# A graph layer on one core: products into spare PSUM columns around a row's end, and the split of the last block's column sums between TensorE and VectorE

**Trace summary.** The page is one execution under the profiler, slowest core; times in us unless marked ns, Lnnn a source line. Parts: engine busy times, 40 slices in busy tenths (PEclk is TensorE's granted clock), DMA queues, the critical chain, the costliest instruction groups (busy, mean ns, idle before and its releaser), DMA issues.

```text
span 815.9 us, 11697 instructions
## 1 busy us (share of the span) xinstructions
PE 604.1 (74%) x4836; PEld 467.6 (57%) x4836; DVE 527.1 (65%) x552; ACT 135.5 (17%) x181; POOL 65.6 (8%) x62
## 2 busy tenths in 40 slices
PE   0344556465656769797778896979898989999893
PEld 0233344253545657585657585858676666788661
DVE  1783874446465869898979889899999950100213
ACT  3704934342322020101010000000000000000102
POOL 0122010000000000100000101010100011111300
PEclk9999566868695959797969696989897989999997
DMA  9999999999999999999999999999999999999994
GB/s 370 422 419 420 421 420 420 422 418 420 403 423 414 420 412 415 412 417 415 419 391 422 371 415 367 414 415 408 420 420 421 418 419 421 420 419 422 420 419 164
DMA packets 50564, 332.31 MB, mean 407 GB/s; under 512 B 5456, under 2 KB 5712, under 8 KB 14416
## 3 DMA queue, kind: packets, MB, share of 16 engines
q1 hardware_dynamic: 50224, 331.37, 98.7%
q10 hardware_dynamic: 288, 0.20, 0.1%
HBM read 329.45 MB, written 2.10 MB: 406 GB/s over the span
## 4 chain that ended last, share of the span: by engine, by line
issue 32%; PE 25%; DVE 24%; DMA 14%; POOL 3%; ACT 1%; DVEq 0%; ACTq 0%; POOLq 0%; SPq 0%
PE acc L518 23%; DVE racc L670 19%; DMA tiles<-adjt_dram 13%; POOL tiles L467 2%; DMA tiles<-consts_dram 1%; PE dps L536 1%; POOL dinv L471 1%; DVE rs L682 1%; PE dps L545 1%; POOL y L475 1%; DVE tiles L710 1%; DVE tiles L701 1%; DVE tiles L703 0%; DVE rs L677 0%; PE acc L563 0%
## 5 line engine op out<-in xcount | busy, mean ns | idle before, releaser
L518 PE MATMUL acc<-tiles,y 128*64 128x256 f32 x4096 | 491.7, 400 | 40.9 <-POOL y L475 20.6
L670 DVE TENSOR_TENSOR racc<-racc,tiles 128x1024 f32<-128x1024 f32 x340 | 418.0, 1229 | 58.2 <-DMA tiles<-adjt_dram 37.5
L518 PEld LDWEIGHTS acc<-tiles,y 128*64 128x64 f32 x4096 | 356.3, 145 | 156.8 <-issue 49.5
L627 ACT ACTIVATE tiles<-tiles 128x2048 f32<-128x2048 f32 (+3 forms) x68 | 105.5, 1553 | 246.2 <-DMA tiles<-adj_dram 246.2
L530 PE MATMUL dps<-cst,tiles 128*128 128x1 f32 x256 | 49.9, 325 | 74.7 <-DMA tiles<-adjt_dram 74.7
L530 PEld LDWEIGHTS dps<-cst,tiles 128*128 128x128 f32 x256 | 48.8, 293 | 81.4 <-DMA tiles<-adjt_dram 81.4
L730 DVE TENSOR_TENSOR tiles<-acc,rs 128x256 f32<-128x256 f32 x16 | 6.7, 417 | 111.7 <-PE acc L518 111.7
L471 POOL TENSOR_TENSOR dinv<-deg,power 128x4 f32<-128x4 f32 x16 | 20.7, 1296 | 546.7 <-DVE deg L691 352.0
L536 PE MATMUL dps<-cst,rs 128*128 128x1 f32 x128 | 29.8, 354 | 26.5 <-DVE rs L682 26.5
L665 DVE TENSOR_TENSOR racc<-tiles 128x1024 f32<-128x1024 f32 x16 | 19.6, 1227 | 40.2 <-DMA tiles<-adjt_dram 39.6
L536 PEld LDWEIGHTS dps<-cst,rs 128*128 128x128 f32 x128 | 28.5, 328 | 27.7 <-DVE rs L682 27.7
(11 more groups left out here) (41 smaller groups left out, 150.2 us busy)
## 6 DMA issues: line engine op xcount, KB each, us to landing
tiles<-adjt_dram SPq DMA_DIRECT2D x239, 1024.0 KB, 15.5
tiles<-adj_dram SPq DMA_DIRECT2D x45, 1024.0 KB, 17.7
tiles<-adjt_dram SPq DMA_DIRECT2D x34, 512.0 KB, 16.0
tiles<-adj_dram SPq DMA_DIRECT2D x12, 768.0 KB, 15.1
tiles<-xn_dram SPq DMA_DIRECT2D x1, 2048.0 KB, 8.1
tiles<-xt_dram SPq DMA_DIRECT2D x2, 1024.0 KB, 17.6
out_dram<-tiles SPq DMA_DIRECT2D x4, 256.0 KB, 2.6
out_dram<-tiles SPq DMA_DIRECT2D x2, 512.0 KB, 2.7
```

Of the source, the lines that this page charges most:

```text
L518: mm = nc.tensor.matmul(row[F * h:F * (h + 1), :], y[:, RB * u["c"] + k, :], tile(ld)[:, k, HALF * h:HALF * (h + 1)], start=opens and k == ...
L627: last = nc.scalar.activation(piece(ld)[:, r], piece(ld)[:, r], ACT.Copy, accum_out=farpart[:, g % 2, k + r, at:at + 1])
L670: nc.vector.tensor_tensor(racc[:], racc[:], tile(ld)[:, 2 * a:2 * a + 2], ALU.add).then_inc(summed, 1)
```

**Starting point.**

| | before |
|---|---|
| median of 3 runs | 816.93 us (816.64 to 818.3) |
| the profiled execution's own time | 817.73 us |
| its span | 815.9 us |
| TensorE, busy share of the span | 604.1 us (74%) |
| VectorE | 527.1 us (65%) |
| ScalarE | 135.5 us (17%) |
| GpSimd | 65.6 us (8%) |
| data moved | 332.31 MB, mean 407 GB/s |
| mean granted clock of TensorE | 0.861 |

**Reference program.**

```python
def reference(x, adj, W, b, gamma, beta):          # x 8192x64, adj 8192x8192, float32
    h = jnp.maximum(_layernorm(x, axis=-1), 0.0)
    A = adj.at[idx, idx].add(1.0)
    d = jax.lax.rsqrt(A.sum(axis=1))
    X = h @ W + b
    out = (d[:, None] * A * d[None, :]) @ X
    mean, var = out.mean(axis=0), out.var(axis=0)
    out = (out - mean) * jax.lax.rsqrt(var + 1e-5) * gamma + beta
    return x + leaky_relu(out, 0.01)
```

**Modification.** TensorE sums the first three of the four 128-row pieces of a row's last block (before: two), and VectorE adds one (before: two). `half_sum` becomes `last_sums`, with a wait for the second transfer ahead of the third piece. A new function `keep_clock` issues products of `y` by `y` into columns that nobody reads: 256 to 511 of the bank `acc[6]` (which rows 12 and 13 use later) or of `dps`. In rows 3 to 11 there are 14, 8 or 3 of them ahead of the row's sums where the planner sees TensorE idle for more than three, two or one loads, started when the load so many places ahead of the closing one has landed; in rows 3 and later, two between the sums and the degrees; and in rows 3 to 11 six behind the degrees where the planner sees TensorE idle for over 2 us. The planner has new durations for these, which also changes the order and slots that it comes to.

```diff
@@ -100,7 +100,7 @@
                 step = new_step("tile", g, c, t)
                 nth += 1
                 step["block"] = nth
-                adds += 1 if nth == 1 else 2
+                adds += 1 if nth in (1, blocks) else 2
                 step["load"]["summed"] = adds
                 if nth == blocks:
                     step["load"]["split"] = g
@@ -123,8 +123,10 @@
     return steps
 
 
-LOAD, TURN, FIRST, ADD, CLOSE, FOLD, PIECE = 2.49, 2.6, 1.25, 2.5, 1.5, 0.75, 2.1
-PRODUCT, COLD, PART, DEGREE, SCALE = 1.97, 3.6, 2.9, 1.5, 2.8
+LOAD, TURN, FIRST, ADD, CLOSE, FOLD, PIECE = 2.49, 2.6, 1.25, 2.5, 0.8, 0.75, 2.1
+PRODUCT, COLD, SCALE = 1.97, 3.6, 2.8
+PART, PART_END, DEGREE = {True: 2.2, False: 3.6}, {True: 1.1, False: 1.9}, {True: 1.1, False: 1.9}
+CLOCK, CLOCK_ROWS = {3: 14, 2: 8, 1: 3}, range(3, 12)
 
 
 def make_plan(steps):
@@ -135,7 +137,7 @@
     for s in (*X_SLOTS, SCRATCH_SLOT):
         free_at[s] = 80.0
     occupant = {}
-    waiting, y_at, begun, parts_done = [], {}, set(), set()
+    waiting, y_at, begun, parts_done, warm = [], {}, set(), set(), {}
     now = dict(pe=0.0, dve=15.0, act=15.0, load=6.0)
 
     def row_of(u):
@@ -163,11 +165,15 @@
                     start, u = max(start, r), d
         waiting.remove(u)
         pe_order.append(u)
+        u["from"] = start
         if u["kind"] == "part":
-            now["pe"] = start + PART
+            idle = start - now["pe"] if u["g"] in CLOCK_ROWS else 0
+            u["ahead"] = max((n for n in CLOCK if idle > LOAD * n), default=0)
+            warm[u["g"]] = u["g"] >= CLOCK_ROWS[0]
+            now["pe"] = max(start + PART[warm[u["g"]]], u["landed"] + PART_END[warm[u["g"]]])
             parts_done.add(u["g"])
         elif u["kind"] == "deg":
-            now["pe"] = start + DEGREE
+            now["pe"] = start + DEGREE[warm[u["g"]]]
             y_at[u["g"]] = now["pe"] + SCALE
             if far_pieces(u["g"]):
                 now["dve"] = max(now["dve"], now["pe"] + 0.3)
@@ -240,7 +246,7 @@
             if step["closes_row"]:
                 g, at = step["g"], now["dve"]
                 half_landed = ld["land"] - LOAD / 2
-                waiting.append(dict(kind="part", g=g, seq=-2, ready=lambda at=half_landed: at))
+                waiting.append(dict(kind="part", g=g, seq=-2, landed=ld["land"], ready=lambda at=half_landed: at))
                 waiting.append(dict(kind="deg", g=g, seq=-1, ready=lambda g=g, at=at: at if g in parts_done else None))
         elif step["kind"] == "again":
             ld["sum_end"] = ld["land"]
@@ -248,6 +254,9 @@
     while waiting:
         assert pe_step(float("inf"))
     assert len(products) == G * G
+    for u, after in zip(pe_order, pe_order[1:]):
+        if u["kind"] == "deg":
+            u["idle"] = u["g"] in CLOCK_ROWS and after["from"] - u["from"] - DEGREE[True] > 2.0
     return products, pe_order, reserved
 
 
@@ -520,12 +529,21 @@
                                               start=opens and k == 0, stop=end and k == RB - 1)
                 mm.then_inc(used, 1)
 
-            def half_sum(g):
+            def keep_clock(n, into, alone):
+
+                for i in range(n):
+                    h = i % 2
+                    nc.tensor.matmul(into[F * h:F * (h + 1), HALF:2 * HALF], y[:, 0, :],
+                                     y[:, 0:RB, :].rearrange("p r f -> p (r f)"), start=alone, stop=alone)
+
+            def last_sums(g):
                 ld = closing_load[g]
                 wait_load(pe, ld)
                 if g >= 1:
                     pe.wait_ge(deg_ready, g)
-                for k in range(RB // 2):
+                for k in range(RB - 1):
+                    if k == 2:
+                        wait_rest(pe, ld)
                     for r in range(RB):
                         nc.tensor.matmul(dps[:, r:r + 1], tile(ld)[:, k, P * r:P * (r + 1)], ones[:, 0:1],
                                          start=k == 0 and r == 0, stop=False)
@@ -587,9 +605,20 @@
                 if kind == "product":
                     product(u)
                 elif kind == "part":
-                    half_sum(u["g"])
+                    free = u["g"] in CLOCK_ROWS
+                    if free:
+                        pe.wait_ge(x_ready, CH)
+                        pe.wait_ge(y_ready, 1)
+                    if free and u["ahead"]:
+                        wait_load(pe, loads[closing_load[u["g"]]["n"] - u["ahead"]])
+                        keep_clock(CLOCK[u["ahead"]], acc[LN_BANKS[1]], True)
+                    last_sums(u["g"])
+                    if u["g"] >= CLOCK_ROWS[0]:
+                        keep_clock(2, dps, False)
                 elif kind == "deg":
                     degree(u["g"])
+                    if u["g"] in CLOCK_ROWS and u["idle"]:
+                        keep_clock(6, acc[LN_BANKS[1]], True)
                 elif kind == "spread":
                     if swaps:
                         pe.wait_ge(other_stat, swaps)
@@ -677,10 +706,8 @@
                         link(nc.vector.tensor_tensor(rs[:], racc[:, 0], racc[:, 1], ALU.add))
                     if step["closes_row"]:
                         wait_rest(dve, ld)
-                        for k in range(2, RB):
-                            dve.wait_ge(summed, sums)
-                            nc.vector.tensor_tensor(rs[:], rs[:], tile(ld)[:, k], ALU.add).then_inc(summed, 1)
-                            sums += 1
+                        nc.vector.tensor_tensor(rs[:], rs[:], tile(ld)[:, RB - 1], ALU.add).then_inc(summed, 1)
+                        sums += 1
                         if pieces := far_pieces(g):
                             dve.wait_ge(far_done, step["fars"])
                             nc.vector.tensor_reduce(farsum[:, g % 2].unsqueeze(2),
```

**Estimate beforehand.** The prediction took the transfer stream, near 420 GB/s, to bound the kernel; of about 7.7 us of holes in the middle it took some 70%, about 5.5 us, as gain, giving 811.4 us, between 807.5 and 817.0.

**Outcome.** Change in run time: +1.6%.

The kernel with the change takes 831.05 us (median of 6 runs, 829.56 to 834.12), the kernel before 817.71 us (6 runs). The ratio is 1.0161, with a 95% interval of 1.0138 to 1.0184: slower by some 13 us.

What follows compares the result with a forecast made beforehand.

Steps and rivals of the forecast that it cites:

- The stream of transfers sets the time: Whole kernel: data rate near 420 GB/s almost throughout, so time falls only where holes, about 7.7 us in all, are filled.
- A later degree makes a larger hole: Behind each row's end: slots come free late there; some 3.6 us a row to gain, about the size of a hole.
- The 2 us: Products in the first 4 us behind a row's end: expected gain of about 2 us from full clock.
- At full clock these take about 0.9 us, beside the remaining add, and the degrees fall from 1.86 to about 0.9 us: Row's end: eight added TensorE passes, 1.8 us at half clock, take about 0.9; degrees drop from 1.86 to about 0.9.
- The products into spare columns fall into idle time of TensorE, which costs nothing: Added products on TensorE: claimed to run only while it is idle, at no cost in time.
- The slower way: Clock falls or is not kept in rows 0 to 2; 1.8 us replaces a 0.7 us add; about 821 us, slower chance 0.13.

**Why the prediction was wrong.**

The prediction was 811.4 us, between 807.5 and 817.0, with 0.68 for a faster kernel; the kernel took 831.05 us.

**The stream of transfers sets the time: right.** Transfers run near 420 GB/s except in holes behind a row's end. The shortfall of the middle 38 slices of the rate grew from 10.0 to 21.4 us, and the span from 815.9 to 827.8 us.

**A later degree makes a larger hole: right, with the sign against me.** I expected some 3.6 us to be gained at each row's end, 1.6 of them by the end of the degrees and 2 in the products behind. In fact the time from the start of VectorE's fold to the end of the degrees grew from 4.06 us to a mean of 5.35 us in rows 2 to 11. In row 10, where it grew to 6.54 us, two windows of 4 us fell to 170 and 164 GB/s, where before one had fallen to 244. The 2 us did not come either (and the 18 passes in 3.81 us that I set against 40 in 4.00 us held the eight of the degrees; a product is two passes in the trace). The first 18 passes of real products were done 5.17 us after the degrees before and 5.49 us after them now, means of rows 2 to 11; with the six spare products behind the degrees left out it was 5.03 us.

**"At full clock these take about 0.9 us, beside the remaining add, and the degrees fall from 1.86 to about 0.9 us": this step failed.** "These" are the eight passes of the third piece. Their price at full clock was right (24 passes in 2.84 us); that they would have full clock was not. Of rows 2 to 11 only rows 4 and 5 had it through all three pieces, and in none of them did the degrees have it (1.79 to 1.87 us). I took the clock as held because products were put there to hold it, and did not look at when they would run. In row 10 the clock fell in a pause of 4.35 us, and the spare products that began after it ran at half clock. There TensorE took 5.28 us for three pieces and 1.87 us for the degrees, and VectorE, done with its one add, stood still for 5.09 us. Even where the 14 products did their work, in row 4, the clock was gone by the degrees: three pieces in 2.84 us, then the degrees in 1.83. The degrees of all rows together went from 29.8 us only to 28.8.

**"The products into spare columns fall into idle time of TensorE, which costs nothing": failed.** The two between sums and degrees took 1.12 us at half clock (0.65 us at full) and stood in the chain: adding them to a kernel with only those ahead of the sums raised its ratio from 1.0064 to 1.0134. With the old split and all spare products the kernel was 0.72% slower than before. Only those ahead of the sums paid: they brought the new split from 1.0103 to 1.0064, at the edge of what the intervals tell apart. What the six behind the degrees cost could not be told; in rows 7 to 9 they held ready products back until 2.55 us after the degrees.

**The slower way: named rightly, too small.** I said that the clock might fall, or not be kept in rows 0 to 2, so that TensorE's third piece took the place of a shorter add, at 821 us. That is what happened, but I allowed for 1 us lost in a few rows, and for a worse order of slots, which cost nothing that could be measured. Rows 2, 3 and 6 to 11, whose third piece ran at half clock, lost 0.3 to 2.5 us from fold to degrees. Row 0 lost 1.9 us as well: there the third piece held back the degrees, behind which VectorE's layer-norm work waits (it starts at 65.74 in place of 63.87 us). Later the rate fell to 184 GB/s in the window from 120 to 124 us, where it had been 426; that row 0 is the cause is not shown, as with the old split and all spare products, where row 0 was on time, that window and the next had 313 and 329 in one execution, the longest of its kernel.

**The main cause.** TensorE's third piece runs at half clock in eight of rows 2 to 11 and lies in the chain from a row's last transfer to its degrees, in place of an add of 0.7 us on VectorE. With every spare product left out and only the split changed, the kernel took 825.62 us, a ratio of 1.0103 (1.0085 to 1.0121); with split and spare products both undone, and only the planner's new order left, the ratio was 1.0008 (0.9993 to 1.0023). Of the 0.95% between them 0.50% came with rows 3 to 11 and 0.45% with rows 0 to 2 and 12 to 15; that it lies in rows 0 to 2 is argued, as the chain is not longer in rows 12 to 15. The second cause is the spare products, 0.64% with the old split; with both the ratio is 1.0161, about what the two costs add up to. By the medians the chain accounts for only a part of that 0.64%, as the spare products lengthened it by 0.5 us a row with the old split, where the new split in rows 3 to 11 cost 0.50% for 1.0 us; the intervals are too wide to be sure, and where the rest would lie is not shown. That the low clock is what makes the third piece dear in the chain is shown within one kernel: with only the products ahead of the sums, fold to degrees took 2.69 us in row 3, where sums and most of the degrees had full clock, and 5.21 us in row 10, where they had not.

The Trainium skill, "TensorE: Matmul & The Clock Gate", section "Part 1: The HAM clock gate", says that the default is the throttled state and that activity releases it. Row 10 agrees as far as the pause goes (the clock was at 0.50 behind a pause of 4.35 us). Row 4 shows that issuing without a pause was not enough there: from 211.36 us on, behind a pause of 1.58 us, TensorE went from one matrix product to the next, and the granted clock still went from 1.00 (211 to 214 us) to 0.70 (214 to 216) and 0.50 (216 to 220).

**What to carry to other kernels.**

Work moved to an engine whose speed depends on what it did before must be priced at the speed that the trace shows at that very place: eight passes took 1.8 us at half clock, and only the hope of full clock made it 0.9. Products that are to keep a clock up belong where the engine waits anyway and must begin before the clock falls; between two steps of the chain they cost their full time, here 1.12 us at the low clock. A stream that is full except for holes answers to the chain that frees its buffers: measure that chain row by row before and after, and not only the busy time, for here VectorE got 11 us less to do and the kernel's time grew by 13.

**What the runs showed of the hardware.**

Around products with one moving column the clock went both ways. In row 4 of the changed kernel 24 such passes ran at full clock (2.84 us), and by the eight of the degrees, behind four wide passes and without a pause between, it had gone (1.83 us). In row 15 the same sequence kept it almost to the end of the degrees (1.05 us):

```profile
671.31 2.84 PE L548 MATMUL dps<-cst,tiles 128*128 128x1 f32 x24 [0.72 <-DMA tiles<-adjt_dram]
674.08 0.65 PE L536 MATMUL dps<-y 128*64 128x256 f32 x4
674.66 1.05 PE L554 MATMUL dps<-cst,rs 128*128 128x1 f32 x8
```

What made the difference is not shown. In rows 12, 13 and 15 of the kernel before, too, the sums had full clock and the degrees had not, but there TensorE stood idle for 2.16 to 2.54 us between the two. Row 12:

```profile
538.10 1.95 PE L530 MATMUL dps<-cst,tiles 128*128 128x1 f32 x16 [2.32 <-DMA tiles<-adjt_dram]
542.57 1.86 PE L536 MATMUL dps<-cst,rs 128*128 128x1 f32 x8 [2.52 <-DVE rs L682]
```

Early in these traces the granted clock does not fit the work: from 58 to 65 us of the changed kernel it reads 1.00, but 24 one-column passes of row 0 took 5.12 us, 0.21 us each, near the 0.22 us of half clock and far from the 0.12 us (2.84 / 24) of full clock. The length of a known instruction tells more there than the column.
